# The order of six matmuls within a half tile of a two-layer graph kernel

**Profiler page.** One profiled execution on the slowest core, in us unless ns is written; L12 is line 12 of the kernel. 1 busy time (PEld: TensorE's weight loads), 2 busy tenths in 40 slices (PEclk: granted clock), 3 DMA queues, 4 the chain that ended last, 5 costly groups with the idle time before them and its releaser, 6 DMA issues.

```text
span 1535.5 us, 21303 instructions
## 1 busy us (share of the span) xinstructions
PE 1487.5 (97%) x6658; PEld 1215.2 (79%) x6658; DVE 1148.0 (75%) x1355; ACT 945.3 (62%) x1050; POOL 232.5 (15%) x279
## 2 busy tenths in 40 slices
PE   7999999999999999999999999999999999998996
PEld 6877788888888888888888888888888887776764
DVE  5988897877879767776776776766766766878785
ACT  5777675665757555565656565555555554767665
POOL 0011100101010102010010200200200222243342
PEclk9999999999999999999999999999999999999998
DMA  8988997988879788877877786786787898888883
GB/s 307 391 346 343 357 373 293 345 325 327 343 275 383 291 298 297 321 291 293 327 290 297 292 323 258 276 324 254 290 304 274 331 378 309 301 316 305 298 315 132
DMA packets 72530, 475.80 MB, mean 310 GB/s; under 512 B 9200, under 2 KB 10352, under 8 KB 18736
## 3 DMA queue, kind: packets, MB, share of 16 engines
q1 hardware_dynamic: 62016, 441.02, 76.0%
q0 software_dynamic: 10480, 34.35, 6.3%
HBM read 458.03 MB, written 17.30 MB: 310 GB/s over the span
## 4 chain that ended last, share of the span: by engine, by line
PE 80%; POOL 6%; DVE 5%; issue 4%; ACT 3%; DMA 1%; SPq 0%; DVEq 0%; ACTq 0%; POOLq 0%
PE acc L773 40%; PE acc L778 20%; PE ps_late L773 11%; PE ps_late L778 6%; DVE a_lo L477 2%; POOL pow_out L660 2%; ACT a_hi L340 1%; ACT wide L405 1%; POOL pow_in L657 1%; DVE stats L490 1%; PE acc L789 1%; POOL shift L656 1%; POOL shift L663 1%; PE ps_hw L804 1%; DVE h L598 1%
## 5 line engine op out<-in xcount | busy, mean ns | idle before, releaser
L477 DVE TENSOR_TENSOR a_lo<-raw,a_hi 128x1024 fp32r<-128x1024 f32 x832 | 1005.2, 1223 | 321.5 <-ACT a_hi L340 282.5
L340 ACT ACTIVATE a_hi<-raw 128x1024 fp32r<-128x1024 f32 x832 | 866.5, 1059 | 442.8 <-PE acc L778 364.7
L773 PE MATMUL acc<-a_hi,z_lo 128*128 128x512 f32 x1024 | 405.6, 396 | 1.7 <-ACT a_hi L340 1.7
L773 PE MATMUL acc<-a_hi,z_hi 128*128 128x512 f32 x1024 | 398.9, 390 | 0.0
L778 PE MATMUL acc<-a_lo,z_hi 128*128 128x512 f32 x1024 | 317.2, 391 | 4.8 <-DVE a_lo L477 4.3
L773 PE MATMUL acc<-a_hi,g_lo 128*128 128x512 f32 x640 | 253.9, 397 | 7.0 <-ACT a_hi L340 7.0
L773 PE MATMUL acc<-a_hi,g_hi 128*128 128x512 f32 x640 | 250.0, 391 | 0.0
L778 PEld LDWEIGHTS acc<-a_lo,z_hi 128*128 128x128 f32 x1024 | 191.2, 188 | 49.7 <-DVE a_lo L477 10.3
L773 PEld LDWEIGHTS acc<-a_hi,z_lo 128*128 128x128 f32 x1024 | 192.3, 188 | 44.7 <-issue 2.6
L773 PEld LDWEIGHTS acc<-a_hi,z_hi 128*128 128x128 f32 x1024 | 192.4, 188 | 42.2 <-issue 2.9
L778 PE MATMUL acc<-a_lo,g_hi 128*128 128x512 f32 x640 | 201.4, 396 | 14.4 <-DVE a_lo L477 13.5
(11 more groups left out here) (83 smaller groups left out, 617.3 us busy)
## 6 DMA issues: line engine op xcount, KB each, us to landing
raw<-tiles SPq DMA_DIRECT2D x416, 1024.0 KB, 4.9
low_spill<-low POOLq DMA_DIRECT2D x35, 256.0 KB, 3.3
low<-low_spill POOLq DMA_DIRECT2D x20, 256.0 KB, 3.3
raw<-x_t SPq DMA_DIRECT2D x4, 1024.0 KB, 10.5
wide<-x_t POOLq DMA_DIRECT2D x16, 256.0 KB, 3.7
x_spill<-x POOLq DMA_DIRECT2D x15, 256.0 KB, 2.7
z_hi<-x_spill POOLq DMA_DIRECT2D x15, 256.0 KB, 5.3
z_lo<-low_spill POOLq DMA_DIRECT2D x15, 256.0 KB, 6.0
```

Source lines behind the costliest of these rows:

```text
L340: nc.scalar.activation(a_hi[:, n, :, :], raw[:, t % RAW, hh * HALF * MB:(hh + 1) * HALF * MB] .rearrange("p (c m) -> p c m", c=HALF), ACT. ...
L477: nc.vector.tensor_tensor(a_lo[:, n, :, :], raw[:, t % RAW, hh * HALF * MB:(hh + 1) * HALF * MB] .rearrange("p (c m) -> p c m", c=HALF), a ...
L773: nc.tensor.matmul(acc[:, :], part[:, c, :], a_hi[:, n, c, :], start=first and c + k == 0, stop=False)
```

**Old kernel.**

| what | before |
|---|---|
| time, median of 3 (lowest to highest) | 1534.46 us (1534.26 to 1536.97) |
| span of the profiled execution | 1535.5 us |
| TensorE (PE): matmuls, busy | 6,658; 1487.5 us, 97% |
| weight loads (PEld): loads, busy | 6,658; 1215.2 us, 79% |
| VectorE (DVE) busy | 1148.0 us, 75% |
| ScalarE (ACT) busy | 945.3 us, 62% |
| one `a_hi` (ACT), one `a_lo` (DVE), mean | 1059 ns, 1223 ns |
| chain that ended last | PE 80%, POOL 6%, DVE 5% |

**Reference program.**

```python
# layer 0
neigh = adj @ x
x = layernorm(x + x @ W_self.T + neigh @ W_neigh.T + b0)
# layer 1
A_t = adj + eye(8192)
D_inv = where(A_t.sum(1) > 0, A_t.sum(1) ** -0.5, 0)
A_norm = D_inv[:, None] * A_t * D_inv[None, :]
out = layernorm(x + relu(A_norm @ (x @ W1.T + b1)))
```

**Change tried.** Within each half tile the two chunks' products with the lo weights come first, and then for each chunk the two products with its hi weights, one after the other. The same six products are added up; TensorE still waits for `a_hi` before the first of them, and for `a_lo` before the first call of the second helper. All four places that call the helpers are changed in the same way.

```diff
-            def high(acc, n, w, first):
+            def low_weights(acc, n, w, first):
                 for c in range(HALF):
-                    for k, part in enumerate((w[1], w[0])):
-                        nc.tensor.matmul(acc[:, :], part[:, c, :], a_hi[:, n, c, :],
-                                         start=first and c + k == 0, stop=False)
-
-            def low_part(acc, n, w, final):
+                    nc.tensor.matmul(acc[:, :], w[1][:, c, :], a_hi[:, n, c, :], start=first and c == 0, stop=False)
+
+            def high_weights(acc, n, w, final):
                 for c in range(HALF):
-                    last = nc.tensor.matmul(acc[:, :], w[0][:, c, :], a_lo[:, n, c, :], start=False,
-                                            stop=final and c == HALF - 1)
+                    for a in (a_hi, a_lo):
+                        last = nc.tensor.matmul(acc[:, :], w[0][:, c, :], a[:, n, c, :], start=False,
+                                                stop=final and c == HALF - 1 and a is a_lo)
                 return last
...
                             pe.wait_ge(s_hi, used + k + 1)
-                            high(bank, n, g, q == 0)
+                            low_weights(bank, n, g, q == 0)
                             pe.wait_ge(s_lo, used + k + 1)
-                            low_part(bank, n, g, q == 2 * SB - 1).then_inc(s_used, 1)
+                            high_weights(bank, n, g, q == 2 * SB - 1).then_inc(s_used, 1)
```

More of the change, by code:

```diff
@@ L846, in _ @@
                         pe.wait_ge(s_hi, used + k + 1)
-                        high(bank, n, z, q % FIRST == 0)
+                        low_weights(bank, n, z, q % FIRST == 0)
                         pe.wait_ge(s_lo, used + k + 1)
-                        last = low_part(bank, n, z, q == FIRST - 1)
+                        last = high_weights(bank, n, z, q == FIRST - 1)
                         if j < SB * s:
@@ L859, in _ @@
                                 pe.wait_ge(s_g, SB * s)
-                            high(acc1, n, g, j == 0 and q % 2 == 0)
-                            last = low_part(acc1, n, g, j == SB * s - 1 and q % 2 == 1)
+                            low_weights(acc1, n, g, j == 0 and q % 2 == 0)
+                            last = high_weights(acc1, n, g, j == SB * s - 1 and q % 2 == 1)
                         last.then_inc(s_used, 1)
@@ L901, in _ @@
                         pe.wait_ge(s_hi, half + 1)
-                        high(bank, k % RING, g, q == 0)
+                        low_weights(bank, k % RING, g, q == 0)
                         pe.wait_ge(s_lo, half + 1)
-                        low_part(bank, k % RING, g, q == 2 * SB - 1).then_inc(s_used, 1)
+                        high_weights(bank, k % RING, g, q == 2 * SB - 1).then_inc(s_used, 1)
                         if first:
```

**Effect.** Run time stayed within half a per cent, up by 0.19%.

| what | before | after |
|---|---|---|
| time, median of 18 runs each (lowest to highest) | 1535.19 us (1534.03 to 1536.97) | 1537.91 us (1535.75 to 1541.30) |
| ratio to before, 95% interval | 1 | 1.0019 [1.0013, 1.0025] |
| span of the profiled execution | 1535.5 us | 1535.3 us |

The kernel became 2.7 us slower (1537.91 - 1535.19), by the interval 2.0 to 3.8 us. The two profiled executions don't show that in their spans: the one of before was the slowest of its 18 runs (1536.97 us), that of after the third fastest of its 18 (1536.82 us). So the traces have to be compared event by event.

The account below looks back on a forecast made before the run. TensorE was taken to set the end where the change acts, with no gain in the steady stretch; earlier waits for a_lo, at most 8 us, were put at 5 us: 1534.5 + 5 = 1539.5 us, range 1533 to 1545.

Parts of the forecast that it names:

- middle class: Whole kernel: time within 0.2% of before, chance 0.30; faster by over 0.2% had 0.13, slower by over 0.2% had 0.57.
- No gain from neighbours with the same weights: TensorE, steady stretch: the second product loads its weights again, 6,658 loads as before, starts still some 0.23 us apart.
- The strongest way to the other side: 2,048 second products: kept weights save 0.01 us each, 20 us in all, ending near 1519 us; no separate chance given.
- The ring hides the earlier wait in the steady stretch: Steady stretch: the wait for a_lo comes 0.45 us earlier, but the ring holds a_lo ahead, so nothing shows.
- A wait of 0.45 us is not given back: Waits ending on VectorE: two more products remain behind each, 0.45 us lost; bound 8 us, put at 5 us.
- the 18 waits of before: Waits for a_lo already ending on VectorE, 17.8 us in all, most once per row block in the last stage.
- that exchange: Waits of TensorE: some of the added a_lo waiting shortens the 15 waits for a_hi; no separate size given.
- New waits: Waits for a_lo: a few new ones appear beside the 18; no separate size given.

**Why the prediction was right, and which term was too large.**

It foresaw a slower kernel, 1539.5 us in a range of 1533 to 1545 us. Measured were 1537.91 us, 0.19% slower; that is just inside its middle class (within 0.2%), to which it gave 0.30, while slower by more had 0.57.

- **Main cause.** The kernel is slower because the wait for `a_lo` stands after two products of a half tile and not after four. Where VectorE is late and TensorE sets the end, two products (0.45 us) more remain behind the wait. That happens five times in series: once in each of the first four rows, and at the entry to the last stage. Five times 0.45 us are 2.3 us; the traces show 2.20 us, and 2.7 us (2.0 to 3.8) were measured. With the wait alone moved and the old order of products kept, the kernel lost 2.6 us (ratio 1.0016 [1.0007, 1.0024]); with the lo weights first and the wait left after four products it lost nothing (0.9996 [0.9987, 1.0005]).
- **No gain from neighbours with the same weights: right.** The prediction read that from one transposition of the kernel before, where the same weights were loaded twice, 0.23 us apart. The changed kernel loads 6,658 times as before, and from one projection to the same one 1001.60 us later both kernels agree to 0.01 us. The strongest way to the other side, 0.01 us saved on each second product, is excluded by that.
- **The ring hides the earlier wait in the steady stretch: right.** From 250 to 1300 us neither trace lists a wait for `a_lo`, and from row 3 to row 15 the distance between the two kernels stays 0.56 us.
- **A wait of 0.45 us is not given back: right in the first rows, wrong in the last stage.** This is the term that was mis-sized, 5 us against the 2.7 us measured and the 2.20 us of the traces. The prediction took the 18 waits of before as 18 possible losses, most of them in the last stage, as if TensorE set the pace there too. Its rows there follow a loop of 14.51 us through ScalarE, VectorE and GpSimd that holds no product. A turn took 14.51 us before and after, and two rows 29.09 us before and 29.08 us even with the wait moved ahead of all six products. The end follows that loop too, so the last row adds nothing either, and the stage costs 0.45 us at its entry alone. In that stage the longer waits for `a_lo` came in place of the waits for `a_hi`, which fell from 8.6 to 1.9 us. The prediction named that exchange, but as a small correction; it was nearly all of that stage. With the new order in the last stage alone the kernel took 1537.41 us against 1537.15 us (ratio 1.0005 [0.9996, 1.0013]), not the 7 us more that one loss per row would have brought.
- **The size came out near partly by luck.** Of the 18 waits only the one at the entry to the last stage is a place where time was lost. The four in the first rows are too short for the profile's list of waits: there a wait is a gap of 0.41 to 0.49 us between starts that are otherwise 0.23 us apart. So 1.75 of the 2.20 us come from waits that the prediction didn't count, and its range, from 1533 us, would have taken in an unchanged time (1535.19 us) as well.
- **New waits: right and harmless.** The waits for `a_lo` in the list rose from 18 to 39, yet those followed by a later wait in the same row, and those within the loop, add nothing. The one in the first half tile of all (0.48 us) counts, and it is new only in the list: before it was a gap of 0.41 us between two starts.

**What to carry to other kernels.**

Ahead of counting waits, ask in each stage which loop sets its period: an engine that idles in every turn may be off it, and a longer way behind a wait there costs nothing in the middle turns (here not even behind the last one, as the end followed the loop too). Don't take the list of waits for a list of losses: of a series of waits the last one counts, and it can be too short to be listed. When the order of products is changed, look at where the semaphore wait ends up: place it as late as the data allow, since on the chain that sets the end all that stands behind a late wait is added to it. Before an order is chosen for the sake of equal weights, look in the trace for a pair that has them already; one pair told here what 2,048 later showed.

**What the runs showed of the hardware.**

The clock of TensorE moved between executions of nearly the same work, by about half of the effect under study. At the entry to the last stage, right after TensorE had waited 2.08 us for `a_lo`, the granted clock of the kernel before was 0.51 from 1304.0 to 1307.4 us, and 1.2 us were lost. Lower clocks there show also in the traces of the kernel with the lo weights first and the wait after four products (2.08 us of wait) and of the one with the new order in the last stage alone (2.53 us); the changed kernel stayed at 1.00 behind an equal wait (2.53 us), as did the one with the wait alone moved (2.54 us). So the length of the wait alone doesn't decide. The Trainium skill, TensorE: Matmul & The Clock Gate, section "What's actually happening", says that the hardware's watch over activity isn't started by the kernel, so the point of a change varies between runs; these traces agree with that, and can't show more. With such a lower clock in one of two traces, their spans compare the clock as much as the change: here they differed by 0.2 us the wrong way, 2.20 us of the change less 1.23 us of clock and 1.19 us of a later start.
